# A gated cross-attention block: a new order for all programs, and one variance operation for groups 0 and 1

## What was changed

The lists of calls of TensorE, ScalarE, VectorE and GpSimd are put into a new order, with the tables of PSUM banks and the waits that belong to it. `variance` for groups 0 and 1 becomes one `scalar_tensor_tensor` over four columns, with `var_add` widened to four columns; for groups 2 and 3 it stays four operations of one column. On GpSimd waits on `ln_var` are added, and the wait on `latT_lo_done` ahead of the first `scale_rows` is gone. In VectorE's list `statistics(1)` now stands behind `t_first(1)`, `variance(1)` behind the last two `a_lo_part` calls, and `statistics(2)` and `statistics(3)` together behind `t_first(7)`. On TensorE `scores(0, 0)` moves between the `t_first` calls and `b_fold(1)` moves forward to group 0. The work in the lists is otherwise the same.

```diff
@@ -129,7 +129,7 @@
         tanh_g = sb("tanh_g", [P, 2])
         gelu_table = sb("gelu_table", [P, 1])
         var_mul = sb("var_mul", [P, 1])
-        var_add = sb("var_add", [P, 1])
+        var_add = sb("var_add", [P, GB])
         kv_st = sb("kv_st", [P, 2, GB, 6])
         kv_mv = sb("kv_mv", [P, 2, GB, 2])
         kv_w = sb("kv_w", [P, 2, GB])
...
@@ -198,17 +198,17 @@
         sc_bank, tr_bank, u_bank, t_bank, y_bank = bank[0:2], bank[2:4], bank[4:6], bank[6], bank[7]
         WARM_BANK = bank[7]
         FOLD_A = [bank[n] for n in (0, 1, 3, 0)]
-        T0_BANKS = [bank[n] for n in (4, 5, 6, 7, 4, 1, 2, 3)]
+        T0_BANKS = [bank[n] for n in (4, 5, 6, 7, 4, 1, 2, 5)]
         T0_FP32 = 4
         T0_ON_DVE = (1, 3, 7)
-        KVT_BANKS = [bank[n] for n in (2, 6, 7, 6)]
-        FOLD_B = [bank[n] for n in (5, 4, 7, 5)]
-        XT_BANKS = [bank[n] for n in (6, 0, 1, 5, 6)]
+        KVT_BANKS = [bank[n] for n in (2, 3, 7, 7)]
+        FOLD_B = [bank[n] for n in (6, 7, 4, 5)]
+        XT_BANKS = [bank[n] for n in (6, 0, 2, 0, 3)]
         YN_BANKS = [bank[n] for n in (6, 3, 1)]
-        Y_LAST = {1: bank[2]}
-        H_BANKS = [(bank[3], bank[7]), (bank[4], bank[6]), (bank[5], bank[1])]
-        H_TILE_BANKS = [[bank[n] for n in (3, 4, 7, 2)], [bank[n] for n in (0, 1, 4, 7)]]
-        O_BANKS = [bank[n] for n in (0, 3, 5, 6, 2)]
+        Y_LAST = {1: bank[7]}
+        H_BANKS = [(bank[6], bank[4]), (bank[3], bank[1]), (bank[6], bank[4])]
+        H_TILE_BANKS = [[bank[n] for n in (7, 2, 1, 0)], [bank[n] for n in (4, 7, 2, 3)]]
+        O_BANKS = [bank[n] for n in (5, 6, 5, 1, 0)]
 
         raw_in = [sem(f"raw_in{n}") for n in range(3)]
         wqk_in = [sem(f"wqk_in{n}") for n in range(2)]
...
@@ -549,221 +549,218 @@
             t_fp32(3)
             pe.wait_ge(t0_out_act, 1)
             t_first(4)
+            pe.wait_ge(a_lo_done, 4)
+            scores(0, 0)
             pe.wait_ge(a_copied[1], 1)
-            pe.wait_ge(a_lo_done, 2)
             t_first(5)
             pe.wait_ge(kvT_out, 2)
+            pe.wait_ge(latT_hi_done, 1)
             t_first(6)
-            pe.wait_ge(a_lo_done, 3)
+            pe.wait_ge(t0_out_dve, 1)
             t_first(7)
+            kv_transposes(1)
             pe.wait_ge(t0_out_act, 2)
-            kv_transposes(1)
-            pe.wait_ge(a_lo_done, 4)
-            scores(0, 0)
+            pe.wait_ge(t0_out_dve, 2)
+            b_fold(0)
             pe.wait_ge(t0_out_act, 4)
             scores(0, 1)
-            pe.wait_ge(kvT_out, 4)
+            pe.wait_ge(t0_out_dve, 3)
+            b_fold(1)
+            scores(1, 0)
+            pe.wait_ge(b_lo_done, 1)
             t_beside(1, 0)
-            pe.wait_ge(t0_out_dve, 1)
-            b_fold(0)
-            scores(1, 0)
+            scores(1, 1)
             t_beside(1, 1)
-            scores(1, 1)
+            scores(2, 0)
             t_beside(1, 2)
-            pe.wait_ge(t0_out_dve, 2)
-            kv_transposes(2)
             pe.wait_ge(t0_out_act, 5)
             p_transposes(0, 0)
-            scores(2, 0)
-            pe.wait_ge(t0_out_dve, 3)
+            scores(2, 1)
+            t_beside(1, 3)
+            pe.wait_ge(kvT_out, 4)
             p_transposes(0, 1)
-            t_beside(1, 3)
-            scores(2, 1)
+            pe.wait_ge(b_lo_done, 3)
+            u_half(0, 0)
             t_beside(1, 4)
-            pe.wait_ge(b_lo_done, 2)
-            u_half(0, 0)
-            p_transposes(1, 0)
...
+            p_transposes(14, 0)
+            pe.wait_ge(pT_lo_done, 28)
+            y_transposes(1)
             pe.wait_ge(yT_out, 2)
             y_quarter(2, 0)
             u_half(14, 0)
-            pe.wait_ge(pT_lo_done, 28)
-            y_transposes(1)
             y_quarter(2, 1)
+            y_quarter(2, 2)
             pe.wait_ge(x1_done, 2)
             p_transposes(14, 1)
-            y_quarter(2, 2)
-            u_half(14, 1)
             p_transposes(15, 0)
-            p_transposes(15, 1)
+            x_transposes(0)
             y_quarter(2, 3)
-            x_transposes(0)
+            r_product(0)
             pe.wait_ge(exp_done, 31)
             x_transposes(1)
+            u_half(14, 1)
             u_half(15, 0)
             pe.wait_ge(exp_done, 32)
             y_transposes(2)
-            r_product(0)
             r_product(1)
+            p_transposes(15, 1)
+            pe.wait_ge(yT_out, 3)
+            y_last(1, 0)
             u_half(15, 1)
             pe.wait_ge(pT_lo_done, 31)
-            y_last(1, 0)
+            x_transposes(2)
+            pe.wait_ge(r_lo_done, 1)
+            h_half(0, 0)
+            pe.wait_ge(u_hi_done, 31)
+            h_half(0, 1)
             pe.wait_ge(pT_lo_done, 32)
-            h_half(0, 0)
...
@@ -918,164 +915,164 @@
             t_first(4)
             t_first(5)
             t_first(6)
+            exp_half(0, 0)
             lat_hi_part(1)
             lat_part(1)
             ctx_part(1)
-            exp_half(0, 0)
-            t_beside(1, 0)
             b_hi_part(0)
             b_hi_part(1)
+            b_hi_part(2)
+            b_hi_part(3)
             exp_half(0, 1)
+            t_beside(1, 0)
+            exp_half(1, 0)
             t_beside(1, 1)
-            exp_half(1, 0)
+            exp_half(1, 1)
             t_beside(1, 2)
             pt_hi_half(0, 0)
-            exp_half(1, 1)
...
@@ -1101,10 +1098,14 @@
             def variance(g):
 
                 dve.wait_ge(ln_mean_var, g + 1)
-                for b in range(GB):
-                    mm = dve.tensor_scalar(kv_w[:, g % 2, b:b + 1], kv_mv[:, g % 2, b, 1:2], var_mul[:, 0:1], var_add[:, 0:1],
-                                           ALU.mult, ALU.add)
-                mm.then_inc(ln_var, 1)
+                if g < 2:
+                    dve.scalar_tensor_tensor(kv_w[:, g, :], kv_mv[:, g, :, 1], var_mul[:, 0:1], var_add[:, :],
+                                             ALU.mult, ALU.add).then_inc(ln_var, 1)
+                else:
+                    for b in range(GB):
+                        mm = dve.tensor_scalar(kv_w[:, g % 2, b:b + 1], kv_mv[:, g % 2, b, 1:2], var_mul[:, 0:1],
+                                               var_add[:, 0:1], ALU.mult, ALU.add)
+                    mm.then_inc(ln_var, 1)
 
...
@@ -1274,251 +1275,251 @@
             a_lo_part(0)
             lat_lo(0)
             a_lo_part(1)
+            t_first(1)
             statistics(1)
             mean_var(1)
-            variance(1)
             a_lo_part(2)
             a_lo_part(3)
-            t_first(1)
+            t_first(3)
+            variance(1)
+            mask_half(0, 0)
             standardise(1)
-            t_first(3)
+            max_half(0, 0)
+            t_first(7)
             statistics(2)
-            t_first(7)
+            statistics(3)
+            lat_lo(1)
+            mask_half(0, 1)
+            b_lo_part(0)
+            max_half(0, 1)
+            mask_half(1, 0)
+            b_lo_part(1)
+            max_half(1, 0)
+            sum_half(0, 0)
+            rsum_half(0, 0)
+            b_lo_part(2)
+            mask_half(1, 1)
+            sum_half(0, 1)
+            max_half(1, 1)
+            rsum_half(0, 1)
+            sum_half(1, 0)
+            mask_half(2, 0)
+            b_lo_part(3)
+            rsum_half(1, 0)
+            max_half(2, 0)
             mean_var(2)
-            mask_half(0, 0)
-            lat_lo(1)
-            max_half(0, 0)
-            mask_half(0, 1)
+            pt_lo_half(0, 0)
...
@@ -1623,112 +1624,115 @@
             pool.wait_ge(ident_zero, 1)
             pool.affine_select(out=ident[:, :], in_=ident[:, :], compare_op=ALU.not_equal, fill=1.0, base=0,
                                pattern=[[-1, P]], channel_multiplier=1).then_inc(ident_done, 1)
+            pool.wait_ge(ln_var, 1)
             rstd(0)
             mask_rows()
-            pool.wait_ge(latT_lo_done, 1)
             scale_rows(0)
             shift_rows(0)
+            pool.wait_ge(ln_var, 2)
+            rows_hi(0)
             rstd(1)
-            rows_hi(0)
+            b2_gate()
             pool.wait_ge(z_done, 2)
-            b2_gate()
             rows_lo(0)
             scale_rows(1)
             pool.wait_ge(latT_lo_done, 2)
             shift_rows(1)
-            rstd(2)
             fold_half(0, 0)
-            pool.wait_ge(z_done, 3)
             rows_hi(1)
+            rows_lo(1)
             fold_half(0, 1)
+            fold_half(1, 0)
             norm_half(0, 0)
             norm_half(0, 1)
-            fold_half(1, 0)
+            norm_half(1, 0)
+            ffn_hi()
+            fold_half(1, 1)
+            fold_half(2, 0)
+            rstd(2)
+            pool.wait_ge(z_done, 3)
+            fold_half(2, 1)
+            norm_half(1, 1)
             scale_rows(2)
-            fold_half(1, 1)
-            norm_half(1, 0)
-            fold_half(2, 0)
...
```

(259 more changed lines are left out.)

353 lines of the change are left out of this document (144 added, 209 removed).

## The computation

```python
# context 64 rows, latents 64 rows per sequence, width 128
x = _layernorm(features, gm, bm);  lat = _layernorm(latents, gl, bl)
q = lat @ Wq
kv_input = concatenate([x, lat], axis=1)
k = kv_input @ Wk;  v = kv_input @ Wv
sim = einsum('bhqd,bhfd->bhqf', q * SCALE, k)      # masked
out = einsum('bhqf,bhfd->bhqd', softmax(sim), v)
attn = out @ Wo
x = x + tanh(g_xattn[0]) * attn
P = _layernorm(x) @ U1;  H = gelu(P @ V1 + b1);  Q = H @ U2
x = x + tanh(g_ffn[0]) * (Q @ V2 + b2)
```

## The kernel as it stood

| | |
|---|---|
| time, median of 3 runs | 149.46 us (148.41 to 149.59) |
| time of the profiled execution | 148.13 us |
| span of its slowest core (core 5) | 146.3 us (cores 145.0 to 146.3) |
| TensorE matmul (PE) | 138.6 us busy, 95% of the span |
| TensorE weight load (PEld) | 122.6 us, 84% |
| VectorE (DVE) | 122.0 us, 83% |
| ScalarE (ACT) | 106.2 us, 73% |
| GpSimd (POOL) | 91.2 us, 62% |
| granted TensorE clock | 1.00 throughout |
| chain that ended last | PE 73%, DVE 12%, DMA 8%, ACT 2%, POOL 2% |

### Profiler output for the unedited kernel

One profiled execution on the slowest core, in us unless ns is written; L12 is line 12 of the kernel. 1 busy time (PEld: TensorE's weight loads), 2 busy tenths in 40 slices (PEclk: granted clock), 3 DMA queues, 4 the chain that ended last, 5 costly groups with the idle time before them and its releaser, 6 DMA issues.

```text
span 146.3 us, 3113 instructions; the slowest of 8 cores (145.0 to 146.3 us)
## 1 busy us (share of the span) xinstructions
PE 138.6 (95%) x1050; PEld 122.6 (84%) x1050; DVE 122.0 (83%) x330; ACT 106.2 (73%) x277; POOL 91.2 (62%) x109
## 2 busy tenths in 40 slices
PE   6979698899999999999999999999999999999993
PEld 2358597798999989999899999999999998989751
DVE  1557979999899999589899993999999998675663
ACT  1157277799999888797898969495976883486770
POOL 1222887799999254998984799747485478142200
PEclk9999999999999999999999999999999999999999
DMA  4968960000000000000000000000000000000013
GB/s 121 210 136 256 342 169 7 0 0 7 0 0 2 4 0 0 0 4 2 0 0 2 4 0 0 0 4 0 0 0 0 4 0 4 0 0 4 0 36 108
DMA packets 3455, 5.23 MB, mean 36 GB/s; under 512 B 656, under 2 KB 2064, under 8 KB 3440
## 3 DMA queue, kind: packets, MB, share of 16 engines
q1 hardware_dynamic: 2928, 4.38, 10.6%
q10 hardware_dynamic: 512, 0.66, 1.7%
HBM read 4.51 MB, written 0.52 MB: 34 GB/s over the span
## 4 chain that ended last, share of the span: by engine, by line
PE 73%; DVE 12%; DMA 8%; ACT 2%; POOL 2%; issue 1%; ACTq 0%; SPq 0%; DVEq 0%
PE bank L413 17%; PE bank L340 13%; PE bank L342 12%; PE bank L341 12%; PE bank L441 9%; DMA w_qk<-wqT 4%; DMA raw<-kv_second 3%; PE bank L473 3%; DVE neg_max L1155 2%; PE bank L532 1%; DVE kv_st L1092 1%; ACT w_qk L894 1%; DVE kv_w L1105 1%; PE bank L505 1%; DVE w_vo L1220 1%
## 5 line engine op out<-in xcount | busy, mean ns | idle before, releaser
L829 ACT ACTIVATE probs<-bank,neg_max 128x128 f32<-128x128 f32 x128 | 36.7, 390 | 7.9 <-DVE neg_max L1155 7.9
L1539 POOL TENSOR_TENSOR probs<-probs,rsum 128x512 f32<-128x512 f32 x32 | 33.0, 1040 | 8.5 <-DVE rsum L1166 8.0
L413 PE MATMUL bank<-kvT,tT 128*128 128x128 f32 x256 | 33.5, 276 | 0.4 <-ACT probs L829 0.4
L413 PEld LDWEIGHTS bank<-kvT,tT 128*128 128x128 f32 x256 | 31.5, 191 | 1.9 <-ACT probs L829 0.8
L1546 POOL TENSOR_TENSOR half_sum<-probs 128x256 f32<-128x256 f32 x32 | 23.4, 735 | 11.5 <-ACT probs L829 9.2
L1171 DVE TENSOR_TENSOR pt_lo<-bank,pt_hi 128x512 fp32r<-128x512 f32 x32 | 21.6, 681 | 1.8 <-ACT pt_hi L836 1.6
L808 ACT ACTIVATE tT<-bank 128x512 f32<-128x512 f32 x29 | 18.3, 629 | 5.5 <-PE bank L342 5.2
L836 ACT ACTIVATE pt_hi<-bank 128x512 fp32r<-128x512 f32 x32 | 19.9, 628 | 2.9 <-PE bank L342 1.4
L1155 DVE TENSOR_REDUCE neg_max<-bank 128x4 f32<-128x512 f32 x32 | 21.5, 678 | 0.1
L848 ACT ACTIVATE u_hi<-bank 128x512 fp32r<-128x512 f32 x28 | 17.5, 635 | 3.7 <-PE bank L342 3.4
L340 PE MATMUL bank<-latT_hi,a_hi 128*128 128x256 f32 x56 | 17.6, 315 | 1.9 <-DVE a_lo L1130 1.4
(11 more groups left out here) (117 smaller groups left out, 275.7 us busy)
## 6 DMA issues: line engine op xcount, KB each, us to landing
w_qk<-wkT SPq DMA_DIRECT2D x2, 256.0 KB, 4.5
w_qk<-wqT ACTq DMA_DIRECT2D x2, 256.0 KB, 6.3
w_vo<-wvT SPq DMA_DIRECT2D x1, 512.0 KB, 6.0
w_vo<-wo SPq DMA_DIRECT2D x1, 512.0 KB, 6.9
raw<-kv_rest SPq DMA_DIRECT2D x1, 512.0 KB, 8.3
x<-x_in SPq DMA_DIRECT2D x1, 512.0 KB, 9.4
out<-raw SPq DMA_DIRECT2D x3, 128.0 KB, 2.0
raw<-kv_second SPq DMA_DIRECT2D x1, 256.0 KB, 5.0
```

The lines of the kernel that those rows point to most:

```text
L413: mm = pe.matmul(sc_bank[h][:, n * P:(n + 1) * P], tT[:, g % 2, k, 2 * c:2 * c + 2, :].rearrange("p h q -> p (h q)"), kvT[:, g % 2, k, :], ...
L829: mm = act.activation(probs[:, e, c, :], sc_bank[h][:, n * P:(n + 1) * P], ACT.Exp, bias=neg_max[:, e, c:c + 1])
L1539: pool.tensor_tensor(v, v, rsum[:, s % 2, HB * h:HB * (h + 1)].unsqueeze(2).to_broadcast([P, HB, KV]), ALU.mult).then_inc(probs_done, 1)
```

## Forecast, written ahead of the run

It took TensorE as the bound, busy 138.6 of 146.3 us, so only early and final idle time could be earned. Sum: 149.46 - 0.8 (variance) - 0.5 (landings) = about 148.2 us, range 146.4 to 149.9 us.

## Measured

New time over old: 0.9896, so faster.

The changed kernel takes 147.12 us (median of 4 runs, 146.92 to 147.49); beside it the kernel before took 149.07 us. Their ratio is 0.9896, with a 95% interval of 0.9863 to 0.993: faster, by about 1% (the two medians alone differ by 1.3%).

A forecast was written before the change was run, and what follows sets the result against it.

The forecast's parts named there:

- The variance taken out earns 0.8 us: Early, at group 1's last two a_lo parts: variance moved from between, t products start about 0.8 us earlier, near 15.9 us.
- 0.5 us back from landings: Early, statistics of group 2 behind the last t copies: more slack against later landings, estimated 0.5 us back.
- The rest of the early idle time mostly stays: TensorE, 12 to 30 us, 2.6 us idle: beyond the variance's gain it mostly remains, two statistics preceding VectorE's mask and maximum.
- The reordered end counted as nothing: End of the kernel: its new order was counted as earning nothing.
- The way to the other side: VectorE, 24 to 30 us: two statistics delay maxima, TensorE waits about 0.9 us in each of two scores; about 150.0 us.

## Looking back

### Why the prediction was right in its outcome and wrong in its terms

The forecast was 148.2 us, faster, in a range of 146.4 to 149.9 us; 147.12 us was measured. The direction held, by the means it named only in part, and that the forecast came this near is partly luck: of the 1.3 us that it counted for the variance and the landings, some 0.7 us can be found as waits of TensorE that went (0.35 us for the a_lo part, 0.33 us for the t copies, means of the cores), and what it put at nothing, the other early waits and the late idle time, gave 1.0 us.

**The main cause.** The changed lists give TensorE work while the rows of group 1 arrive and are made ready: between its first fold and 32 us it stands 1.48 us instead of 2.68 us (means of eight cores), and in the profiled execution no core stands over 1.77 us, where one had 3.34 us. A kernel with the changed lists up to the last softmax and the old end behind them, seven calls moved to fit, measured 0.9903 of the kernel before (0.9873 to 0.9932), with 1.55 us of early idle time; the whole change measured 0.9896. The rest is 0.4 us of late idle time that went (0.43 to 0.02 us); the kernel with the seven calls moved lost most of that as well (0.13 us left), so a few placements are enough for it. The new start alone, on the old middle, was tried only in parts, so what is shown is that start and middle together carry the gain.

**"The variance taken out earns 0.8 us": mis-sized, and not kept alone.** The operation is as short as forecast on seven of eight cores of the changed kernel, 0.21 us. But the price was read from one core, on which the rows of group 1 landed late as well and TensorE's wait for the a_lo part was 1.40 us; on five of eight cores it was 0.4 us, and 0.2 us or more of it stays after the change. In the mean this wait fell by 0.35 us. With the variance part alone the first t products came 0.45 us sooner on the mean (7.70 us behind the first fold for 8.15 us; the four quickest cores of the kernel before had 7.9 us), and the time did not fall (1.0018, interval 0.9987 to 1.0049). On five cores the operation, in its new place, met a product of GpSimd and took 0.92 to 1.30 us, and on these five TensorE then waited 0.3 to 0.6 us for the standardised rows of group 1.

**"0.5 us back from landings": not as a term of its own.** The waits for the copies of the t products were 0.33 us in the mean, longest on the three cores on which the rows of group 2 landed late. With the variance part and the statistics of group 2 moved behind the last t copy, the time was again that of before (1.0007, interval 0.998 to 1.0033): these waits went, and the wait for the next t products' rows grew to 0.7 us. In the profiled execution the whole new order does make the cores alike, by having other work in those gaps. Not in every execution: of two kernels with the same early lists, each had one core with more early idle time, 2.69 and 2.28 us, on which a VectorE operation was held beside one of GpSimd.

**"The rest of the early idle time mostly stays": the step that failed.** It does not stay: the waits for `latT_lo`, the low part of group 1's transposed rows (0.4 to 0.5 us on four cores), for the t copies (0.3 to 1.1 us on four) and for the first probabilities (0.2 to 0.3 us on all) are all gone, 0.9 us in the mean with a wait for standardised rows on one core. This stood in the diff, where the scores and both value folds move ahead of group 1's products. Parts of it do not earn it. TensorE's first scores and first value fold moved, with VectorE's copies left behind the variance, cost 0.9% (1.0094); on six cores the variance also met GpSimd's product there and took 0.78 to 1.25 us. With VectorE and ScalarE set to match, but without the second value fold and the rest of the new lists, the time stayed as before (0.9997). What else is needed was not tried piece by piece.

**"The reordered end counted as nothing": half right.** The new end on the old lists was worth nothing (0.9998). But in the whole change 0.4 us of late idle time went, and the end has to fit the new start for that start to pay: with the old end put behind the changed lists unmended, TensorE stood 1.75 to 1.9 us there and the gain was lost (1.0007 and 1.004, by where the cut lay). The lists fix how many calls lie between a product and the one that uses it, and a cut shortens that distance.

**The way to the other side**, late maxima and then two waits of 0.9 us for exponentials, did not come: TensorE waits 0.4 us for exponentials once, as before. The kernel whose start was moved on TensorE, VectorE and ScalarE without the second value fold had one such wait, of 1.0 us, but not by late maxima: they were ready at 25.20 us, and ScalarE began the exponentials only at 25.89 us, behind its copies of the folded value weights.

### What to carry to other kernels

On an engine that is 95% busy, count its idle time per stage on all cores, and ask for each wait what other work could stand there; taking away one producer's delay may only show the next wait, and an operation in a new place can meet another engine's work and take longer there. A hybrid of two in-order lists has a seam of its own: look at its waits before taking a missing gain as proof, and mend the seam before judging. And idle time taken away is not all gained: here 1.2 us of early idle time gave 0.76 us by the scores of the last sequence, as TensorE was busy 0.5 us longer up to there.

### What the runs showed of the hardware

The one-operation variance of group 1 took 0.21 us on seven cores of the changed kernel, but 0.92 to 1.30 us on five of eight cores when it was put alone into the kernel before. On each of these GpSimd was in a product of its own, and the operation ended with it; core 0 of that run, timeline:

```profile
15.80 1.28 POOL L1561 TENSOR_TENSOR kv<-kv,row 128x512 f32<-128x512 f32 x1
15.81 1.30 DVE L1105 SCALAR_TENSOR_TENSOR kv_w<-kv_mv,var_mul,var_add 128x4 f32<-128x4 f32 x1
```

GpSimd's product ended at 17.08 us, VectorE's four columns at 17.11 us. The four one-column operations of the kernel before took 0.82 us beside the same product, without such a stretch. `latT_lo` of group 0, 0.41 us on most cores, took 1.51 us on core 5 of the kernel with the changed lists up to the last sequence's scores:

```profile
10.68 1.27 POOL L1553 TENSOR_TENSOR kv<-kv,row 128x512 f32<-128x512 f32 x1
10.72 1.51 DVE L1122 TENSOR_TENSOR latT_lo<-kvT,latT_hi 128x256 fp32r<-128x256 f32 x1
```

The Trainium skill, page "SBUF — State Buffer", section "SBUF: two separate sides", says that VectorE and GpSimd share a pair of ports as an exclusive lock for the whole instruction, and that a VectorE operation with two inputs in SBUF takes part in it against a GpSimd operation that reads SBUF; these runs agree (1.30 us for 0.21 us).

The change moves these meetings. GpSimd's product in the rows just shown is `scale_rows(0)`, and the wait on `latT_lo_done` ahead of it is what the change took away. Core 5 of that kernel, and core 5 of the one with the changed lists up to the last softmax (1.38 us), then stood 1.2 and 1.1 us for the a_lo part, and these are the two cores with 2.69 and 2.28 us of early idle time. In the profiled execution of the changed kernel itself it did not happen. The new wait on `ln_var` ahead of GpSimd's `rows_hi(0)` holds that call until the variance is through: on the slowest core it starts at 16.96 us, 0.07 us behind the variance's end at 16.89 us. It does not hold the product ahead of it, and on core 3 the variance began beside that and took 0.60 us. The place of the variance counts as well: behind two t copies, with no such wait, it took 0.21 us on all eight cores. What either wait is worth was not measured by itself.
